# Five attention layers on one core: seven PSUM banks shared by a table, norms scaled on ScalarE, bulk loads on ScalarE's queue

## The diff under test

- The seven banks beside that of the heads form one pool. A table, `BANK_OF`, names the bank of each max, score and small product in the order of the steps, and each waits for the previous occupant of its own bank to be read.
- `ORDER` is another list.
- A norm becomes `x * rstd + shift`: VectorE also negates the mean, GpSimd multiplies it with rstd (a second op behind the power), and ScalarE applies scale and bias in two activations, in layers 0 to 3.
- The gathered RoPE rows shrink from 256 to 32 float32; ScalarE widens them (one activation of 128x512 for each sequence).
- The loads of rows, x and the weights of layers 1 to 3 and of the modulation are issued on ScalarE's queue instead of SyncE's, without a wait ahead of them.
- In a split, part 1 is made first and its copies into the stack go out before part 2 is there. A third of q_stack's memset moves from VectorE to GpSimd; the first clearing of v_cols goes behind the first gathers.

```diff
-SMALL_BUFS, MAX_BUFS, SCORE_BUFS = 2, 3, 2
+BANKS = 7
...
-          ("max_t", 1), ("max_t", 4),
-          ("norm", 0), ("norm", 1), ("norm", 2))
+          ("max_t", 1), ("max_t", 4))
...
-ROPE_COLS = 2 * D
+ROPE_COLS = 4 * DH
...
 ORDER = (
-    "HLHLLRPPLSDDPDSRDPPHLSRmDmLmLPmmmmmDSmXPmTmmDPHPDYmLmSmGmsDmsXGmDsLmmTssRYmSssmmvmDsmmvmmssmvmsGDsmvsLmvXmsmsmTsPPvSvm"
...
+    "LHLLHLLLLRRLPRSDPPDSRDDHPPGGmSRLmDmmmRGmmDmPLmXmmDmTmmSDHPPmmmXmYGDmPSmRssmsTRmsYsmmPssmmsmSFvmvmsDssmmmDsvvSssDXmmvTm"
...
+BANK_OF = (
+    "0123456012345601234516023145602312415261503462150324160532410652341056324105623145601243052631524036152403546120534261"
...
+    writers = [st for st in steps if st[0] in ("max", "score", "small")]
+    bank = {st: int(b) for st, b in zip(writers, "".join(BANK_OF), strict=True)}
+    for st in writers:
+        occupant[st] = last_on.get(bank[st])
+        last_on[bank[st]] = st
...
             engine.wait_ge(s_, 16 * len(SLOTS) * n_)
             part = parts_of(kind, u)
             full, rest = q_f[:, u % 2, which, :], split_r[:, u % 2, which, :]
+            second, third = part_done(kind, u, 1), part_done(kind, u, 2)
+            ops.tensor_tensor(part[1], full, part[0], ALU.subtract).then_inc(second[0], 1)
             link(ops.tensor_tensor(rest, full, part[0], ALU.subtract))
-            link(ops.tensor_tensor(part[1], full, part[0], ALU.subtract))
...
-            clear_v(0)
+            nc.gpsimd.memset(q_stack[:, STACK_BUFS - 1, :, :].rearrange("p h t -> p (h t)").bitcast(U32), 0).then_inc(q_set, 1)
...
-                    nc.gpsimd.tensor_tensor(rstd[:, :], var_eps[:, :], minus_half[:, :], ALU.pow).then_inc(rstd_ready, 1)
-                    pool.wait_ge(rstd_ready, no(*st) + 1)
...
+                    link(nc.gpsimd.tensor_tensor(rstd[:, :], var_eps[:, :], minus_half[:, :], ALU.pow))
+
+                    nc.gpsimd.tensor_tensor(shift[:, :], less_mean[:, :], rstd[:, :], ALU.mult).then_inc(rstd_ready, 1)
...
-                    if n >= MAX_BUFS:
-                        pe.wait_ge(max_taken, n - MAX_BUFS + 1)
-                    out = ps_max[n % MAX_BUFS]
+                    if occupant[st]:
+                        pe.wait_ge(*emptied(occupant[st]))
+                    out = ps[bank[st]]
...
+                elif st[0] == "expand":
+                    b = st[1]
+                    act.wait_ge(gathered[b], NT * 16)
+                    nc.scalar.activation(rope_wide[:, b, :, :, :].rearrange("p n f (r e) -> p (n f r) e", e=PAIRS),
+                                         rope_rows[:, b * NT:(b + 1) * NT, :].rearrange("p n r -> p (n r)")
+                                         .unsqueeze(2).broadcast_to([P, NT * ROPE_COLS, PAIRS]), ACT.Copy
+                                         ).then_inc(rope_expanded, 1)
+                elif st[0] == "apply":
...
+                    act.wait_ge(rstd_ready, no("norm", u, st[2]) + 1)
...
+                        last = nc.scalar.activation(normed[:, qt, :], src[:, qt, :], ACT.Identity,
+                                                    bias=shift[:, qt:qt + 1], scale=rstd[:, qt:qt + 1])
```

More of the change, by code:

```diff
@@ new lines @@
+    "mNvvvDmmmvXNvvDvNSPTOPODPmmYOmmsSNssDsPvvsDsmmmNsmvvsNvXvvvSDTPODPYmmODmmsssDSmOSssmvvssNmsNvmXvvvvvDGTNODPPYmmPmSOmms"
+    "smsSmsmvssssXODvvvDDvTvNYvvPNOONssODPNDPSmDmPmNsmvvmNssmsmDmMMXvSTDsYsvvvPMmmvvDSMssOPmmsSODvmssssmOsNDmmDvvvXvvvvNPOT"
+    "NPOMmOYMmNsmmmsNMmmmsvMDNvmsssmPMmmMmmFSDssvvvmmXvMTvDvPSFMPDOPmYSmOsssmsODDPmmDssmsNvsNSvDmssmmmsvvsmNPmmmsMmmXFmmMvv"
+    "TsYmmssmMmmmSmvDFvMssOPmmOsmssOsssmvvmSsmDmXsDsNNPvsvNTsNsDNsYsPNvvmmmmDmvvNssOPmmOsmssOsssSmSvvmsDNmsNvsNmmsvDsmsmNDP"
@@ new lines @@
+    "PmssNXvmmmmNSvTvDvNmOPmmPOmYssmsSONsmmsmsssvvmmNsDmDmDsvssvNssssNPNXmNmvvTmmmSmvvNYODPmmOsmsmsssOSPssmsDNvmmmmDmvNXsvs"
+    "NsNsPvNTssNDmsmvmmmmvNsmPYmDmsmvvSmsmmssODPssmssSmvvDDsmsssOvXTYvssOmmmmssvvmmssvvssmmssXOssvvTXssmsmsmYvTvOmYssmsXmOm"
+    "svTvsmssvvssYXsssTOvvssssvYvssssOvvvvOOOO"
+)
+BANK_OF = (
+    "0123456012345601234516023145602312415261503462150324160532410652341056324105623145601243052631524036152403546120534261"
+    "0354261305241632405163204516320456103425061503641253064125310645321065420361504263150426310543216045320146532104653210"
+    "5321406523140652314062534102653401265340126534012634510624351062435102645310246532106453210653421065431206542301654203"
+    "1652043152604316502431605231045610234561024365140263501243560142365014326054310256314502631405263415026314502613042561"
+    "3042516304521634025163042516032415602314560231405623140652314065246351204362054136204153620145360214536102456301243506"
+    "12345602314052631450236510346251034625140362516420364512306452103654210365241034652014365320614532061"
@@ L149, in make_schedule @@
     streams = {
-        "N": [s for u in units if PHASE[u] < 4 for s in [("norm", u, 0), ("apply", u, 0), ("stats", u, 1), ("norm", u, 1),
-                                                         ("small", "norm_t", u)]
-              if s[0] == "small" or (s[0] != "apply" if PHASE[u] == 3 else s[2] == 0)],
+        "N": [s for u in units if PHASE[u] < 4 for s in
+              [("norm", u, 0), ("apply", u, 0)]
+              + ([("affine", u, 0), ("stats", u, 1), ("norm", u, 1), ("apply", u, 1)] if PHASE[u] == 3 else [])
+              + [("small", "norm_t", u)]],
         "O": [("small", k, u) for u in units for k in ("unstack", "heads_t", "out_proj")],
@@ L163, in make_schedule @@
         "s": [("score", u, c) for u in units for c in range(n_chunks(u))],
-        "R": [("rope", b, 0) for b in range(B)],
+        "R": [s for b in range(B) for s in (("expand", b, 0), ("rope", b, 0))],
         "G": [("small", "mod", 0), ("small", "gate", 0), ("gate_store", 0, 0), ("gate_spread", 0, 0), ("small", "gamma", 0)],
@@ L183, in build @@
         seen[st[0]] = order[st] + 1
+    writers = [st for st in steps if st[0] in ("max", "score", "small")]
+    bank = {st: int(b) for st, b in zip(writers, "".join(BANK_OF), strict=True)}
+    small_bank = [bank[st] for st in writers if st[0] == "small"]
+    occupant = {}
+    last_on = {}
+    for st in writers:
+        occupant[st] = last_on.get(bank[st])
+        last_on[bank[st]] = st
     def no(*step):
@@ L247, in build @@
         rstd = sb("rstd", [P, NT])
+        shift = sb("shift", [P, NT])
+        less_mean = sb("less_mean", [P, NT])
         normed = sb("normed", [P, NT, D])
         hidden = sb("hidden", [P, 4, T])
-        ps_max = [ctx.enter_context(nc.psum_tensor(f"ps_max{i}", [P, BANK], F32)) for i in range(MAX_BUFS)]
-        ps_score = [ctx.enter_context(nc.psum_tensor(f"ps_score{i}", [P, BANK], F32)) for i in range(SCORE_BUFS)]
+        ps = [ctx.enter_context(nc.psum_tensor(f"ps{i}", [P, BANK], F32)) for i in range(BANKS)]
         ps_heads = ctx.enter_context(nc.psum_tensor("ps_heads", [P, BANK], F32))
-        ps_smalls = [ctx.enter_context(nc.psum_tensor(f"ps_small{i}", [P, BANK], F32)) for i in range(SMALL_BUFS)]
         const_loaded = sem("const_loaded")
@@ L268, in build @@
         pos_ready = sem("pos_ready")
+        rope_expanded = sem("rope_expanded")
         rope_turned = sem("rope_turned")
@@ L289, in build @@
         small_ready = sem("small_ready")
-        small_used = [sem(f"small_used{i}") for i in range(SMALL_BUFS)]
+        small_used = [sem(f"small_used{i}") for i in range(BANKS)]
         max_scored = sem("max_scored")
@@ L308, in build @@
         rstd_ready = sem("rstd_ready")
[L309 removed]
+        applied = sem("applied")
         dve_chain = sem("dve_chain")
@@ L337, in used, with emptied @@
         def used(n):
-            return small_used[n % SMALL_BUFS], n // SMALL_BUFS + 1
+            return small_used[small_bank[n]], small_bank[:n + 1].count(small_bank[n])
+        def emptied(st):
+            if st[0] == "small":
+                return used(no(*st))
+            return (max_taken if st[0] == "max" else exped), no(*st) + 1
         def operands(kind, u):
@@ L403, in split_done, with part_done @@
         def split_done(kind, u):
-            return (q_split if kind == "q" else k_split)[u % 2], u // 2 + 1
+            return (q_split if kind == "q" else k_split)[u % 2], 2 * (u // 2 + 1)
+        def part_done(kind, u, part):
+            if part == 0:
+                return first_part_done(kind, u)
+            return (q_split if kind == "q" else k_split)[u % 2], 2 * (u // 2) + part
         def split(engine, ops, link, kind, u):
@@ L415, in split @@
             full, rest = q_f[:, u % 2, which, :], split_r[:, u % 2, which, :]
+            second, third = part_done(kind, u, 1), part_done(kind, u, 2)
+            ops.tensor_tensor(part[1], full, part[0], ALU.subtract).then_inc(second[0], 1)
             link(ops.tensor_tensor(rest, full, part[0], ALU.subtract))
-            link(ops.tensor_tensor(part[1], full, part[0], ALU.subtract))
-            done = split_done(kind, u)
-            ops.tensor_tensor(part[2], rest, part[1], ALU.subtract).then_inc(done[0], 1)
```

(89 more changed lines are left out.)

63 lines of the change are left out of this document (30 added, 33 removed).

## The program it belongs to

```python
def _mha(x, qkv_w, qkv_b, proj_w, proj_b):          # layer 1; 2 crosses the halves
    q, k, v = _heads(x, qkv_w, qkv_b)
    return _attend(q, k, v) @ proj_w + proj_b       # softmax(q k^T / sqrt(8)) v
...
x = _L0_xattn_ref(x, ctx, pos, pos, ...)            # RoPE from pos, then x + attention
x = _L1_xattn_ref(x, ctx, ...)                      # x + gate * mha(mod(ln(x))), cross, MLP
x = _L2_xattn_ref(x, ctx, ...)                      # ln(x + attention) * gamma + beta
x = _L3_xattn_ref(x, ctx, ...)                      # x + attention(ln(x)), weights quantised
```

## Where the time went without the edit

| what | value |
|---|---|
| median of 3 runs | 326.67 us (325.97 to 326.98) |
| the profiled execution: its own time, its span | 323.99 us, 322.2 us |
| busy, share of the span | PE 88%, VectorE 77%, ScalarE 71%, GpSimd 57% |
| chain that ended last | PE 49%, VectorE 23%, issue 8%, ScalarE 6%, GpSimd 6%, DMA 4% |

### Profiler output for the unedited kernel

One profiled execution on the slowest core, in us unless ns is written; L12 is line 12 of the kernel. 1 busy time (PEld: TensorE's weight loads), 2 busy tenths in 40 slices (PEclk: granted clock), 3 DMA queues, 4 the chain that ended last, 5 costly groups with the idle time before them and its releaser, 6 DMA issues.

```text
span 322.2 us, 8824 instructions
## 1 busy us (share of the span) xinstructions
PE 282.4 (88%) x3152; PEld 159.6 (50%) x3152; DVE 248.7 (77%) x549; ACT 229.4 (71%) x486; POOL 183.9 (57%) x269
## 2 busy tenths in 40 slices
PE   4448999889998888899889899989989999899994
PEld 3324534434444556567567566555453545444432
DVE  5446899999776598879666785988988889888812
ACT  2121256778888776697787869988877878798881
POOL 7783410685696886747485836682667876720000
PEclk9995789999999999999999999999999999999998
DMA  4589254803131332232222112212121313030001
GB/s 125 147 216 253 74 139 118 256 18 77 35 92 29 77 85 52 67 101 75 65 69 60 42 38 69 65 35 54 50 68 38 80 32 90 22 83 21 17 4 33
DMA packets 40747, 24.73 MB, mean 77 GB/s; under 512 B 4856, under 2 KB 39552, under 8 KB 40576
## 3 DMA queue, kind: packets, MB, share of 16 engines
q1 hardware_dynamic: 39024, 22.70, 26.9%
q0 software_dynamic: 384, 1.05, 1.4%
q10 hardware_dynamic: 1296, 0.42, 0.5%
HBM read 7.56 MB, written 0.54 MB: 25 GB/s over the span
## 4 chain that ended last, share of the span: by engine, by line
PE 49%; DVE 23%; issue 8%; ACT 6%; POOL 6%; DMA 4%; SPq 2%; POOLq 0%; ACTq 0%; DVEq 0%
PE ps_small L664 13%; PE ps_heads L664 13%; DVE neg_max L1034 9%; PE ps_score L664 8%; PE ps_max L664 8%; DVE normed L466 3%; DMA rope_wide<-in_rope,pos_row 3%; POOL normed L466 2%; PE ps_small L838 2%; SPq L436 2%; DVE stats L997 2%; ACT probs L886 2%; PE ps_small L852 2%; POOL rstd L635 2%; PE ps_small L842 1%
## 5 line engine op out<-in xcount | busy, mean ns | idle before, releaser
L1034 DVE TENSOR_REDUCE neg_max<-ps_max 128x2 f32<-128x512 f32 (+1 forms) x256 | 160.7, 681 | 20.5 <-PE ps_max L664 19.5
L886 ACT ACTIVATE probs<-ps_score 128x512 f32<-128x512 f32 x256 | 141.2, 600 | 21.6 <-PE ps_score L664 19.4
L664 PE MATMUL ps_score<-q_stack,k_stack 64*128 64x256 bf16 (+1 forms) x640 | 81.8, 252 | 0.7 <-DMA q_stack<-max_rows 0.2
L664 PE MATMUL ps_max<-k_stack,q_stack 62*128 62x256 bf16 (+1 forms) x640 | 77.9, 257 | 2.3 <-DVE neg_max L1034 1.5
L664 PE MATMUL ps_heads<-probs,v_cols 128*32 128x256 f32 (+1 forms) x1280 | 77.2, 344 | 0.2 <-ACT probs L886 0.2
L664 PEld LDWEIGHTS ps_max<-k_stack,q_stack 62*128 62x128 bf16 x640 | 34.8, 95 | 32.6 <-DVE neg_max L1034 15.6
L664 PEld LDWEIGHTS ps_score<-q_stack,k_stack 64*128 64x128 bf16 x640 | 34.9, 94 | 31.6 <-ACT probs L886 19.2
L664 PEld LDWEIGHTS ps_heads<-probs,v_cols 128*32 128x32 f32 x1280 | 29.7, 108 | 23.3 <-issue 13.8
L416 POOL TENSOR_TENSOR split_r<-q_f,k_parts 128x256 f32<-128x256 f32 x20 | 13.4, 671 | 45.1 <-issue 35.5
L664 PE MATMUL ps_small<-src_t,w 128*128 128x256 f32 x96 | 32.0, 441 | 1.3 <-ACT k_parts L927 0.4
L635 POOL TENSOR_TENSOR rstd<-var_eps,minus_half 128x2 f32<-128x2 f32 x20 | 14.4, 718 | 25.7 <-DVE var_eps L1002 25.7
(11 more groups left out here) (110 smaller groups left out, 395.2 us busy)
## 6 DMA issues: line engine op xcount, KB each, us to landing
k_stack<-k_parts SPq DMA_DIRECT2D x120, 64.0 KB, 2.1
q_stack<-q_parts SPq DMA_DIRECT2D x114, 64.0 KB, 2.1
w<-in_w SPq DMA_DIRECT2D x3, 512.0 KB, 4.1
gates<-gate_row SPq DMA_DIRECT2D x1, 1536.0 KB, 6.7
rows<-in_rows SPq DMA_DIRECT2D x1, 704.0 KB, 7.2
w<-in_w SPq DMA_DIRECT2D x1, 576.0 KB
q_stack<-max_rows SPq DMA_DIRECT2D x36, 8.0 KB
ctx_t<-in_ctx_t SPq DMA_DIRECT2D x4, 128.0 KB, 2.9
```

Of the source, the lines that this page charges most:

```text
L664: return nc.tensor.matmul(out, lhs_t, rhs, start=start, stop=stop, **k)
L886: nc.scalar.activation(probs[:, n % PROB_BUFS, :], ps_score[n % SCORE_BUFS][:, :], ACT.Exp, scale=SCALE).then_inc(exped, 1)
L1034: nc.vector.tensor_reduce(dst, src, AX.X, ALU.max, negate=True).then_inc(max_taken, 1)
```

## Measured

Change in run time: -6.9%.

The changed kernel takes 304.09 us (median of 4 runs, 301.64 to 304.85) where the kernel before takes 326.32 us: a ratio of 0.9315, with a 95% interval of 0.9249 to 0.9381. It is 22 us faster. The span of the profiled execution falls from 322.2 to 303.0 us.

A forecast was written before the change was run, and what follows sets the result against it. The prediction took TensorE to set the end, walking a fixed list and stopping for late banks, norms or transfers. From 326.67 us it took 5 for the start, 9 for banks and 0 for norms: 313 us, between 302 and 327.

The forecast's parts named there:

- the start: Start of the kernel: two sequences gathered first, an eighth of the bytes, bulk loads off SyncE; 4 to 5 us saved.
- the banks: Weight loads for maxima and scores: seven pooled banks let TensorE run ahead, saving a quarter of 34.8 us, about 9 us.
- the norms: Norm chain: VectorE loses the scaling, GpSimd and ScalarE get more work, chain about as long as before; 0 us counted.
- "in play": TensorE's waits for VectorE in the norms, 6.3 us, named as open to change; 0 us counted for the norms.
- fear of a fuller ScalarE: Norms and scores held back by another 0.2 us in each of 20 units; part of the 331 us case, slower 0.17.
- The wait of 5.4 us: Start: the part of TensorE's 8.1 us wait for gathered RoPE rows that the prediction put on the second gather.
- The rival that the prediction named: Start: bulk loads, free to start at once, delay the first gather, about 5 us; with fuller ScalarE 331 us, slower 0.17.

## Afterwards

### Why the prediction was right in direction and short in size

The forecast was 313 us, 302 to 327, and faster; measured were 304.09 us, so way and range held. The sum counted 5 us for the start, 9 us for the banks and nothing for the norms. The total came out 9 us short, and it would have been further off if the start had not been counted too high: that part is luck.

**The main cause of the 22 us** is a new list of steps under which TensorE's matmuls follow each other more closely, and two things that this list needs to pay: seven banks for all kinds, and ScalarE in place of VectorE and GpSimd for the norms and of SyncE for the bulk loads. With the new list and its pool alone, TensorE's busy time fell from 282.4 to 267.4 us, which is 15.0 of the 16.8 us by which it fell in all. But its idle time grew from 39.8 to 50.7 us, so that the kernel took 322.03 us against 325.82 before. The other edits took the idle time back, to 37.4 us: with everything but the norms on ScalarE the kernel took 313.73 us (against 324.81), and with the whole change 304.09. With its seven banks split by kind as before (three, two, two), the whole change took 374.92 us, 71 us more. Also taken out of the whole one at a time, the norms on ScalarE cost 9.6 us (313.73), the table against plain rotation 7 us (311.1), the loads' queue 3.5 us (307.6). These prices do not add up to 22, since each part is judged under a list that was made for it. The shorter gathered rows, the earlier second part and the moved memset were not tried by themselves; between 322.03 and 304.09 us they have what the norms and the loads leave, some 5 us by these medians and 3 by the ratios.

The spans of the profiled executions, one for each kernel and up to 3 us off its median, show where it lies. They are divided at the first maxima; the last two columns are TensorE's busy time and the rest of the span:

| kernel | first maxima at, us | from there to the end, us | TensorE busy, us | idle, us |
|---|---|---|---|---|
| before | 26.07 | 296.1 | 282.4 | 39.8 |
| new list and pool alone | 30.84 | 287.3 | 267.4 | 50.7 |
| all but norms on ScalarE | 24.27 | 284.9 | 263.4 | 45.8 |
| all but loads on ScalarE's queue | 29.56 | 277.4 | 264.1 | 42.9 |
| whole change | 24.48 | 278.5 | 265.6 | 37.4 |

The division is not at equal work: the new list has the products of the modulation ahead of the first maxima (2.9 us in the kernel before, where they come later) and the third sequence's transposes behind them (1.1 us), so some 2 us of TensorE's work moved ahead.

- *Banks, 9 us counted.* The term stood for TensorE running ahead with seven banks, as a quarter of the 34.8 us that weight loads for maxima and scores had waited for VectorE and ScalarE. In the changed kernel these waits are 10.5 and 12.7 us (with those of the projections, which share the row), at least 11.6 less, and the body got 296.1 - 287.3 = 8.8 us shorter by list and pool, 7 us or so at equal work. The size was near, though the quarter was a guess. The reason was too narrow: the pool by itself, under the old list, took 329.54 us against 325.82. The old list never has a third score in a row, and with a rough table the pool only moved waits from the scores to other products. The new list without that room took 374.92 us, so it is list and pool together that gain.
- *Norms, 0 counted.* This is the step that failed: the prediction counted 0 because the norm's chain would be about as long as before. It was that long: from VectorE's last operation on the variance to the end of the second scaling a norm took 2.40 us before and 2.33 us after, in the mean of 20 (this and the table are worked out from the operations' rows in the traces). But these are chains under two lists, and the move is worth what it saves under the new one:

| kernel | chain in layers 0 to 2, us | in layer 3, us | TensorE's wait for normed rows, us | TensorE idle from variance to transposes, 16 times, us |
|---|---|---|---|---|
| before | 2.29 | 2.55 | 8.6 | 9.6 |
| new list and pool alone | 3.01 | 2.54 | 9.0 | 17.4 |
| all but norms on ScalarE | 2.88 | 2.55 | 7.9 | 15.9 |
| whole change | 2.41 | 2.21 | 1.1 | 4.7 |

  With the new list and the scaling left on VectorE, VectorE is in the middle of maxima when the power on GpSimd is done: in layers 0 to 2 it came to the scaling 1.11 us after the power in the mean, and up to 3.1. These twelve delays add up to 13.3 us, and VectorE spent 12.8 of them on maxima. Under the old list the mean was 0.17 us. On ScalarE the scaling starts 0.64 us after the power, with the second GpSimd operation in between. So under the new list the move takes 0.3 to 0.5 us off each chain, and 11.2 us off TensorE's idle time while norms run (15.9 to 4.7), near the 9.6 us that it is worth by the medians. Against the kernel before, a chain of the same length costs TensorE less, as the new list has more other work for it meanwhile: 2.4 us for each norm in place of 2.0. The prediction named 6.3 us of such waits "in play" and then counted nothing for them, with VectorE's relief put inside the bank term. The second GpSimd operation that it set against them, behind the power's 0.705 us, is small:

```profile
L655 POOL TENSOR_TENSOR shift<-less_mean,rstd x20: 194/194/197, 67.3 to 261.7; 128x2 f32<-128x2 f32 x20
```

  The scaling itself, two activations in a row, took 0.49 to 0.53 us each by its medians on ScalarE, a little over the 0.48 us that the prediction had as the most; as they overlap, the 40 of them took 18.2 us, below its 19. Before, one took 0.798 us on GpSimd, and on VectorE anything from 0.332 to 1.154 us, as the tile's rows in the kernel before show (min/median/max ns):

```profile
L466 DVE TENSOR_SCALAR normed<-x,mean_var,rstd x16: 332/772/1070, 64.8 to 209.5; 128x128 f32<-128x128 f32 x16
L466 DVE TENSOR_SCALAR normed<-gated,mean_var,rstd x8: 333/560/1154, 119.0 to 153.0; 128x128 f32<-128x128 f32 x8
L466 POOL TENSOR_SCALAR normed<-gated,mean_var,rstd x8: 791/798/802, 227.4 to 272.4; 128x128 f32<-128x128 f32 x8
```

  The prediction's fear of a fuller ScalarE came true in a small way: its busy share rose from 71% to 79%, its share of the chain that ended last from 6% to 16%, and weight loads for the products with v waited 8.7 us for exponentials against 4.1 before. TensorE itself waited only 1.5 us for them there, less than the move had ended.
- *Start, 5 us counted.* The first maxima came 1.6 us earlier (26.07 to 24.48), not 5. The wait of 5.4 us that the prediction wanted to save was read wrongly: it was for the third sequence's gather, not the second's, as the kernel before gathers two sequences first, too. It is gone because the new list has that sequence's transposes behind the first maxima. The rival that the prediction named took 3.2 us of what this gained: the bulk loads start at once and hold up the first gather. In the changed kernel's chain it lands 5.64 us after its last issue (first row); before it was 2.78 us, with eight times the bytes in each row (second row):

```profile
7.58 5.64 DMA rope_rows<-in_rope,pos_row
7.65 2.78 DMA rope_wide<-in_rope,pos_row
```

  That the loads do it is shown by putting them alone back on SyncE's queue: TensorE's first transposes then start at 10.79 us (first row), in the whole change at 14.02 (second row).

```profile
10.79 1.08 PE L796 MATMUL ps_heads<-ident_f,rope_wide 128*128 128x128 f32 x4 [3.02 <-ACT rope_wide L911]
14.02 1.09 PE L790 MATMUL ps_heads<-ident_f,rope_wide 128*128 128x128 f32 x4 [6.05 <-ACT rope_wide L915]
```

  The Trainium skill says in "DMA: Bandwidth & Descriptors", section "Queues, rings and completion order", that each DMA engine goes round the queues it has work for, a packet at a time. The trace agrees in that a gather with little of its own to move was still slowed by others' loads; it does not show the turns. Against the new list with the loads on SyncE the start is still 5 to 6 us earlier (29.56 and 30.84 to 24.48), since copies into the stacks no longer land late: those of the first q took 2.2 us in the median, against 6.5 with the loads alone back on SyncE and 9.4 with list and pool alone. That stack copies would no longer queue behind the loads was in the prediction, and it held. With list and pool alone TensorE also waited 5.1 us for the modulation's weights.

What stays open: how much of the body's gain the new list would give with the norms in place but a different order around them, and whether the pool would pay under the old list with a table made for it. The old list could not be run with the new steps in places made for it; with them put by hand it took 350.6 us with split banks and 351.35 us pooled.

### What to carry to other kernels

In a kernel where every engine walks a fixed list, buffers and the list are one thing. Before pricing a larger pool, count in the order how many of one kind stand in a row, and ask which other steps will then wait for the shared buffers: here the pool under the old list moved waits from scores to other products and gained nothing, and the new list without the pool lost 71 us. Price a move between engines by the wait that it ends on the engine that sets the end, under the list that the kernel will have, and not by the length of the moved chain under the old one (here that chain was as long after as before, 2.33 and 2.40 us, and the move was still worth 9.6 us). And when a new order wants some data earlier, check which queue has to deliver it, and what else stands on it.

### What the runs showed of the hardware that was not expected

- On GpSimd a 128x2 multiplication took 0.194 us, a power of the same shape 0.705 us on average: two operations with the same name in the trace and the same size, 3.6 times apart.
- A 128x128 activation with scale and bias from tiles, both operands in SBUF, took 0.522 us in the mean, more than the 0.491 us of a 128x256 one that reads PSUM with a bias. But the second of the two in a row started 0.38 to 0.40 us after the first, so 24 of them kept ScalarE busy for 10.9 us, 0.45 us each. The Trainium skill, "ScalarE: Activation LUTs", section "What ACT_TABLE_LOAD costs", gives 186 ns and 0.833 ns for each element for an activation without operands from tiles, about 93 ns more for each such operand, and an overlap of about 93 ns of one with the next. Worked out from these figures, two such operands and 128 elements would be an estimate of 0.479 us, with 0.386 us from start to start. The trace of the changed kernel agrees: its shortest took 0.477 us, and 0.384 us is the shortest time from start to start.
